# A recommender tower on one core: other orders of pairs in the first chunk, and the third chunk's gathers moved on GpSimd

## What was changed

Layers 1 and 2 of the first chunk get orders of their own. In layer 1 both W pairs (2 and 6) are contracted first; pair 2 is made first, pair 6 fourth. In layer 2, which had the order of the other chunks, pair 3 (W) is made and contracted first. On GpSimd, in the first chunk alone, the four gathers of the third chunk that stood after the low parts of layer 1 now stand between the low parts of pairs 1 and 4 of layer 2, and the four gathers of the fourth chunk, three of which stood before the low part of pair 1 and one after it, all stand after the low part of pair 4. The functions that say which product of a block is made last, and which contraction opens and closes a sum, take the first chunk's order where it applies. Nothing changes in the other 31 chunks.

```diff
-FIRST_MADE = [0, 3, 2, 1, 4, 6, 7, 5]
-FIRST_USE = [2, 0, 3, 6, 1, 4, 5, 7]
+FIRST_MADE = {1: [2, 0, 3, 6, 1, 4, 7, 5], 2: [3, 0, 1, 2, 4]}
+FIRST_USE = {1: [2, 6, 0, 3, 1, 4, 5, 7], 2: [3, 0, 1, 2, 4]}
...
@@ gpsimd, chunk @@
-                early = 0 if starts_at_zero(c) else 1
+                first = starts_at_zero(c)
                 take_low(1, c, s, 0)
                 take_low(1, c, s, 3)
-                gather_two(half, early)
+                if not first:
+                    gather_two(half, 1)
                 take_low(1, c, s, 4)
                 take_low(1, c, s, 7)
-                gather_two(half + early, half - early)
+                if not first:
+                    gather_two(half + 1, 3)
                 if three_ahead:
                     free_buffer(b, next_turn)
                     stage_rows(c + 3, b)
...
                 if three_ahead:
                     rows_there()
-                gather_three(0, 3)
-                take_low(2, c, s, 1)
-                gather_three(3, 1)
-                take_low(2, c, s, 4)
+                if first:
+                    take_low(2, c, s, 1)
+                    gather_two(half, half)
+                    take_low(2, c, s, 4)
+                    gather_three(0, half)
+                else:
+                    gather_three(0, 3)
+                    take_low(2, c, s, 1)
+                    gather_three(3, 1)
+                    take_low(2, c, s, 4)
...
@@ vector, chunk @@
-                order, n = (FIRST_MADE, 6) if first else (MADE[1], 4)
+                order, n = (FIRST_MADE[1], 6) if first else (MADE[1], 4)
...
                 dve.wait_ge(h2_ready, c + 1)
+                if first:
+                    make(2, c, s, 3)
                 make(2, c, s, 0)
...
                 make(2, c, s, 2)
-                make(2, c, s, 3)
+                if not first:
+                    make(2, c, s, 3)
                 make(2, c, s, 4)
...
@@ tensor, chunk @@
-                contract(1, c, s, y1, FIRST_USE if first else USE[1])
+                use = FIRST_USE if first else USE
+                contract(1, c, s, y1, use[1], first=use[1][0], last=use[1][-1])
...
-                contract(2, c, s, y2, USE[2])
+                contract(2, c, s, y2, use[2], first=use[2][0])
```

More of the change, by code:

```diff
@@ L82 @@
            for n in (1, 2) for k in "WPD")
-assert all([g for g in MADE[1] if KIND[1][g] == k] == [g for g in order if KIND[1][g] == k]
-           for order in (FIRST_MADE, FIRST_USE) for k in "WPD")
-assert FIRST_USE[0] == USE[1][0] and FIRST_USE[-1] == USE[1][-1]
+assert all([g for g in MADE[n] if KIND[n][g] == k] == [g for g in order[n] if KIND[n][g] == k]
+           for n in (1, 2) for order in (FIRST_MADE, FIRST_USE) for k in "WPD")
+assert FIRST_USE[1][-1] == USE[1][-1]
 def shift(k, q):
@@ L93, in in_block, with last_made @@
     return g * PAIR // BLOCK
-def last_made(layer, block=None):
-    order = MADE[1] if layer == 1 else MADE[2] + TAIL
+def last_made(layer, block=None, c=None):
+    made = FIRST_MADE if starts_at_zero(c) else MADE
+    order = made[1] if layer == 1 else made[2] + TAIL
     return [g for g in order if block in (None, in_block(g))][-1]
@@ L371, in block_free @@
                     if not first:
-                        g = last_made(2, b)
+                        g = last_made(2, b, c - 2)
                         sp.wait_ge(made[KIND[2][g]], number(2, c - 2, g) + 1)
@@ L553, in pass_on0 @@
                 if not starts_at_zero(c):
-                    g = last_made(1)
+                    g = last_made(1, None, c - 1)
                     act.wait_ge(made[KIND[1][g]], number(1, c - 1, g) + 1)
@@ L761, in hidden1_low, with take_weights_low @@
                                         hid1_high[n][m], ALU.subtract).then_inc(hid1_ready, 1)
+            def take_weights_low(n):
+                dve.wait_ge(high_weights, 1 + n)
+                nc.vector.tensor_tensor(wl[n][:, :, :], wraw[n], wh[n][:, :, :],
+                                        ALU.subtract).then_inc(low_weights, 1)
             def layer1(c, s, turn, pairs):
                 for g in pairs:
-                    if first_of_block(FIRST_MADE if starts_at_zero(c) else MADE[1], g):
+                    if first_of_block((FIRST_MADE if starts_at_zero(c) else MADE)[1], g):
                         dve.wait_ge(xsh_loaded[s % 2][in_block(g)], LOADED * (turn + 1))
@@ L812, in _ @@
             layer0(0, 0, 1)
[L813 to L816, removed]
+            take_weights_low(1)
+            take_weights_low(2)
             dve.wait_ge(low_weights, 3)
@@ L840, in _, with contract @@
         def _(pe):
-            def contract(layer, c, s, y, pairs):
+            def contract(layer, c, s, y, pairs, first=None, last=None):
                 for g in pairs:
                     kind, n, k = KIND[layer][g], number(layer, c, g), slot(layer, c, s, g)
-                    start, stop = g == USE[layer][0], g == (USE[1][-1] if layer == 1 else TAIL_USE[-1])
+                    start, stop = g == first, g == last
                     if kind == "W":
@@ L859, in contract @@
                     for m, (w, z) in enumerate(terms):
-                        last = nc.tensor.matmul(y, w, z, start=start and m == 0,
+                        done = nc.tensor.matmul(y, w, z, start=start and m == 0,
                                                 stop=stop and m == len(terms) - 1)
-                    last.then_inc(used[kind], 1)
+                    done.then_inc(used[kind], 1)
             def layer0(c, s):
@@ L891, in chunk @@
                 wait(pe, kept1_ready, c)
-                contract(1, c, s, y1, FIRST_USE if first else USE[1])
+                use = FIRST_USE if first else USE
+                contract(1, c, s, y1, use[1], first=use[1][0], last=use[1][-1])
                 if not first:
-                    contract(2, c - 1, s - 1, y2, TAIL_USE)
+                    contract(2, c - 1, s - 1, y2, TAIL_USE, last=TAIL_USE[-1])
                 if not last:
@@ L927, in _ @@
                 chunk(c, c % UNROLL)
-            contract(2, CHUNKS - 1, CHUNKS - 1, y2, TAIL_USE)
+            contract(2, CHUNKS - 1, CHUNKS - 1, y2, TAIL_USE, last=TAIL_USE[-1])
             pe.wait_ge(kept1_ready, CHUNKS)
```

## The program it belongs to

```python
for i in range(n_layers):
    B, F, E = x0.shape
    G = h.shape[1]
    z = (x0[:, :, None, :] * h[:, None, :, :]).reshape(B, F * G, E)
    y = jax.nn.relu(jnp.einsum('oc,bce->boe', Ws[i], z) + bs[i][None, :, None])
    if i != n_layers - 1:
        half = y.shape[1] // 2
        x_keep, h = (y[:, :half, :], y[:, half:, :])
    else:
        x_keep, h = (y, y)
    xs.append(x_keep)
return jnp.sum(jnp.concatenate(xs, axis=1), axis=2)
...
h = jnp.maximum(h @ W_top1 + b_top1, 0.0)
h = jnp.maximum(h @ W_top2 + b_top2, 0.0)
y = h @ W_top3
```

## Where the time went without the edit

| | before |
|---|---|
| median of three runs | 953.27 us |
| profiled execution: time, span | 954.04 us, 952.2 us |
| TensorE busy | 925.1 us (97%) |
| VectorE busy | 894.2 us (94%) |
| GpSimd busy | 746.6 us (78%) |
| ScalarE busy | 587.8 us (62%) |
| granted TensorE clock, mean | 0.998 |
| TensorE waited, from 20 us on to 60 us | 2.5, 1.5 (twice, together), 1.3 and 1.3 us |

### Its profile

The page is one execution under the profiler, slowest core; times in us unless marked ns, Lnnn a source line. Parts: engine busy times, 40 slices in busy tenths (PEclk is TensorE's granted clock), DMA queues, the critical chain, the costliest instruction groups (busy, mean ns, idle before and its releaser), DMA issues.

```text
span 952.2 us, 12000 instructions
## 1 busy us (share of the span) xinstructions
PE 925.1 (97%) x3166; PEld 596.0 (63%) x3166; DVE 894.2 (94%) x826; ACT 587.8 (62%) x708; POOL 746.6 (78%) x514
## 2 busy tenths in 40 slices
PE   2889999999999999999999999999999999999999
PEld 1456666666666666666666666666666666666665
DVE  1799999999999999999999999999999999999981
ACT  2466666656666666666665666666566666666654
POOL 6888888888888889888889888888888888865520
PEclk9999999999999999999999999999999999999999
DMA  6845543454455345445534543554445345434000
GB/s 205 324 153 191 195 170 136 181 190 148 158 195 184 132 171 189 156 146 195 192 132 163 189 178 129 191 195 145 151 185 192 126 178 195 169 136 174 1 1 0
DMA packets 44846, 153.37 MB, mean 161 GB/s; under 512 B 10039, under 2 KB 23095, under 8 KB 28568
## 3 DMA queue, kind: packets, MB, share of 16 engines
q1 hardware_dynamic: 34600, 147.97, 41.5%
q0 software_dynamic: 8192, 2.11, 2.8%
q10 hardware_dynamic: 2032, 3.02, 0.9%
HBM read 148.87 MB, written 4.20 MB: 161 GB/s over the span
## 4 chain that ended last, share of the span: by engine, by line
PE 94%; POOL 2%; DMA 1%; DVE 1%; issue 1%; ACT 0%; SPq 0%; ACTq 0%; POOLq 0%
PE banks L860 79%; PE banks L870 11%; POOL gathered L420 1%; PE banks L947 1%; PE banks L884 1%; DMA xsh<-x_scratch 1%; PE banks L876 1%; DVE pfull L716 0%; PE banks L955 0%; PE banks L886 0%; POOL plow L431 0%; DMA base_sb<-in_field_base 0%; DMA gathered<-in_tables,rows_now 0%; DVE whole L716 0%; DMA x_scratch<-gathered 0%
## 5 line engine op out<-in xcount | busy, mean ns | idle before, releaser
L431 POOL TENSOR_TENSOR plow<-pfull,phigh 128x1024 fp32r<-128x1024 f32 x192 | 456.2, 2392 | 99.3 <-ACT phigh L548 98.4
L860 PE MATMUL banks<-whole,w_whole 128*128 128x512 f32 x640 | 296.4, 594 | 2.5 <-DVE whole L716 2.5
L420 POOL DMA_INDIRECT gathered<-in_tables,rows_now x256 | 244.9, 957 | 67.7 <-issue 58.4
L548 ACT CAST phigh<-pfull 128x1024 fp32r<-128x1024 f32 x192 | 201.2, 1048 | 95.9 <-DVE pfull L716 94.1
L548 ACT CAST dhigh<-banks 128x1024 fp32r<-128x1024 f32 x160 | 162.3, 1014 | 144.2 <-DVE banks L716 143.3
L716 DVE TENSOR_TENSOR pfull<-xsh,banks 128x1024 f32<-128x1024 f32 x192 | 232.6, 1212 | 0.6 <-DVE w_low L815 0.6
L716 DVE TENSOR_TENSOR banks<-xsh,banks 128x1024 f32<-128x1024 f32 x160 | 195.9, 1225 | 10.4 <-ACT banks L525 9.2
L725 DVE TENSOR_TENSOR dlow<-banks,dhigh 128x1024 fp32r<-128x1024 f32 x160 | 194.8, 1218 | 1.1 <-ACT dhigh L548 1.1
L716 DVE TENSOR_TENSOR whole<-xsh,banks 128x1024 f32<-128x1024 f32 x160 | 194.0, 1213 | 0.0
L860 PE MATMUL banks<-phigh,w_high 128*128 128x512 f32 x384 | 191.1, 498 | 1.3 <-POOL plow L431 1.3
L860 PEld LDWEIGHTS banks<-whole,w_whole 128*128 128x128 f32 x640 | 121.0, 189 | 106.7 <-issue 95.3
(11 more groups left out here) (60 smaller groups left out, 590.2 us busy)
## 6 DMA issues: line engine op xcount, KB each, us to landing
xsh<-x_scratch SPq DMA_DIRECT2D x127, 1024.0 KB, 6.5
xall<-x_scratch SPq DMA_DIRECT2D x31, 256.0 KB, 3.0
gathered<-in_tables,rows_now POOLq DMA_INDIRECT x256, 3.4
x_scratch<-gathered SPq DMA_DIRECT2D x126, 32.0 KB, 1.5
xsh<-x_scratch SPq DMA_DIRECT2D x2, 512.0 KB, 5.6
wt_sb<-in_wt SPq DMA_DIRECT2D x2, 512.0 KB
pfull<-in_w_split ACTq DMA_DIRECT2D x1, 768.0 KB, 4.8
pfull<-in_w_split ACTq DMA_DIRECT2D x1, 640.0 KB, 5.9
```

Of the source, the lines that this page charges most:

```text
L420: pool.indirect_dma_start(out=gathered[s][:, n * EMBED:(n + 1) * EMBED], out_offset=None, in_=tables, in_offset=bass.IndirectOffsetOnAxis( ...
L431: nc.gpsimd.tensor_tensor(plow[k][:, :, :], pfull[:, k, :, :], phigh[k][:, :, :], ALU.subtract).then_inc(low["P"], 1)
L548: nc.scalar.copy((phigh if kind == "P" else dhigh)[k][:, :, :], full).then_inc(high[kind], 1)
L860: last = nc.tensor.matmul(y, w, z, start=start and m == 0, stop=stop and m == len(terms) - 1)
```

## Forecast, written ahead of the run

The prediction took TensorE as the bound from about 57 us on, with late GpSimd low parts delaying it: 953.3 + 5.5 (next group later) + 1.0 (what follows) = 959.8 us, range 957.8 to 962.3.

## On the chip

The kernel now needs 0.75% more time.

The changed kernel takes 960.77 us (median of four runs, 959.34 to 961.98) beside 953.35 us (953.13 to 954.62) for the kernel before: 1.0075 times as long, with a 95% interval of 1.0061 to 1.009. That is 7.4 us slower; 959.8 was forecast. The profiled execution, the longest of the four (961.98 us), has a span of 960.2 us, 8.0 more than before.

The account below looks back on a forecast made before the run.

Parts of the forecast that it names:

- 5.5 for GpSimd's late row: First to second chunk: TensorE's group after GpSimd's low parts and gathers starts at 78.9 instead of 73.42, 5.5 us later.
- 1.0 for what follows: After that group: 1.0 us added for GpSimd still behind at the second chunk's layer 2 and a low clock after waits.
- TensorE has no idle time from 57 us on: From about 57 us, TensorE has no idle time worth naming, so the first chunk's loss or gain carries to the end.
- layer 1 end about 1.8 us earlier: First chunk, layer 1: the first whole pair, waited for 2.50 us, is made first; layer 1 ends about 1.8 us earlier.
- four gathers filled GpSimd's idle time at the end of layer 1: First chunk: before, four gathers filled GpSimd's idle time while layer 1 ended and h2 was made; now it stays empty.
- GpSimd's row of low parts and gathers: GpSimd, from layer 2's pair 1 low part at 52.1 through the second chunk's low parts: ends at 77.5 instead of 70.84.
- TensorE's next group: TensorE contracts the last pair of GpSimd's row in 1.4 us, then starts this at 78.9 instead of 73.42, 5.5 later.

## Afterwards

### Why the kernel became slower, and where the prediction was right

**Main cause.** The kernel became 7.4 us slower because the change moved gathers on GpSimd's list from a stretch in which that engine had to wait for its next low part anyway to one in which low parts are due. Of the eight gathers seven had stood before the low part of pair 1 of layer 2 in the first chunk, and one between it and the low part of pair 4. A gather takes 1.25 us of GpSimd from start to start. In the changed kernel GpSimd was idle for 8.04 us before the low part of pair 1. The four gathers behind that low part and the four behind the next then made the low part of pair 4 ready at 62.3 us of the span instead of 59.4, and the second chunk's first one at 69.5 instead of 61.8. TensorE waited 4.22 us for the one and 2.25 for the other, where it had waited for neither before. With the gathers put back and the new orders of pairs kept, the kernel took 0.9987 times as long as the one before (0.9977 to 0.9996), and TensorE's waits for GpSimd fell from 8.0 to 2.1 us. So the gathers' places are shown to be the cause of all of the loss, and the orders to give a little (0.4 to 2.2 us by the interval; by the traces, set to the same start, 0.4).

**It is GpSimd that is held, not the data that come late.** Two runs tell this apart. With the third chunk's gathers early and only the fourth chunk's behind the low parts, the kernel was still slower, 1.0052. With the third chunk's gathers as late as in the change and only the fourth chunk's put forward, it was 1.0045 instead of 1.0075, and TensorE's wait for the second chunk's first low part was gone. And behind 30 us of the span neither TensorE nor VectorE ever waits for a DMA in the changed kernel.

The prediction gave 959.8 us as the time before plus 5.5 for GpSimd's late row and 1.0 for what follows. Step by step:

- *TensorE has no idle time from 57 us on in the kernel before, so that a loss in the first chunk is carried to the end.* Right: in the second chunk one and the same group (the tail of layer 2) began 7.96 us later, at 81.38, and the span grew by 8.0.
- *The new order lets layer 1 end about 1.8 us earlier.* Nearly right: layer 0 of the second chunk, which stands right behind it, began at 45.83 instead of 47.16, and 1.6 earlier if the two executions are set to the same start (VectorE's first product of layer 1 at 30.24 and 29.99). Besides the shorter wait the trace shows another gain that this step did not name: from 34 to 38 us the granted clock had been 0.63 and 0.52, and was 1.00 now.
- *Before, four gathers filled GpSimd's idle time at the end of layer 1.* There were more: four, then the low part of a square, then three more (49.11 to 52.59). The sum behind it counts all eight moved gathers, so this costs it nothing.
- *GpSimd's row of low parts and gathers ends at 77.5 instead of 70.84.* Right within 0.3: it ended at 77.78 (73.02 + 4.76), and the low part it began with started at 52.64 where 52.1 was forecast.
- *TensorE's next group then begins 1.4 after the last low part of that row, 5.5 later than before.* This is the step that failed. The last low part of that row was not what TensorE waited for; the first one was. Pair 0 of the second chunk, its first split pair, began at 69.61 instead of 62.87, 6.74 later, and behind it TensorE has seven pairs of its own to contract, 10.55 us at the full clock in the kernel before. 69.61 + 10.55 is 80.2, already past the 78.9 that the last low part would have allowed. So the first late low part set the loss, and that 5.5 came within 1.3 us of 6.74 is in part luck, since it was worked out at a delivery that held up nothing. GpSimd's last low part of layer 1 was ready at 77.8 and TensorE took it up at 79.97.
- *1.0 more, for GpSimd still behind in the second chunk's layer 2 and for a low clock.* The clock was there and the other was not: behind 81 us TensorE had no wait for GpSimd. The granted clock fell to 0.50 (1.2 GHz) after both waits, and the seven pairs took 11.77 us instead of 10.55. With matmuls whose results nobody reads put into the two waits the clock stayed at 1.00 and they took 10.21, and the ratio was 1.0063 instead of 1.0075, with intervals that overlap. The 10.55 and the 10.21 differ because the first of the seven pairs stood right behind another matmul in the kernel before (0.63 us to its second matmul) and behind a wait here (0.34). So the term was 1.2 us set against the kernel before and 1.6 against the run in which the pairs also follow a wait. The sum was 6.74 + 1.22 = 7.96 in the trace; the medians are 7.4 apart.

The low clock behind the first wait cost nothing more, since the second wait took it up: pair 4 of layer 2 and the second chunk's first whole pair took longer, and the wait behind them was 2.25 us. With those unread matmuls in the waits and the clock at 1.00, 4.0 us lay between the end of that whole pair and the next pair's start (64.89 to 68.90).

On the lower clock the records give 0.43 us from one matmul of a split pair to the next (63.43 to 63.86) and 0.23 on the full one (76.02 to 76.25). The Trainium skill, page "TensorE: Matmul & The Clock Gate", section "Wait — 56ns, not 53.3ns?", gives 426.7 ns for 512 columns at 1.2 GHz, with which this agrees, and 215.7 ns at 2.4 GHz, where these matmuls of a rounded fp32 type measured 0.23 us: the measurement decides here.

A gather is 0.95 us of GpSimd in the records, and in the kernel before it landed 3.4 us after its issue (median). The Trainium skill, page "Perfetto Trace Analysis", section "DMA Instruction — SWDGE (GPSIMD)", says that the record of such a transfer ends when GpSimd's cores have written the last descriptor, not when the data have moved. This trace agrees: the next instruction of GpSimd starts 0.97 us after a gather's start (66.23 to 67.20), long before a landing could be.

### What to carry to other kernels

A transfer that GpSimd issues is work on GpSimd's own list: count it (here 1.25 us each) and put it where that engine waits anyhow, not in front of what TensorE needs next. When a row of deliveries comes late, set each delivery against the consumer's own work behind it: the first late one may bind and not the last. After waits of TensorE like those here (1.83, 2.25 and 4.22 us), allow for a lower clock behind them, but count it only where no further wait takes it up.

### What the runs showed of the hardware beyond expectation

A plain fp32 matmul of 512 columns took 0.86 us at the full clock: where unread fp32 matmuls followed a whole pair directly, its two began at 63.17 and the next ones at 64.89, 1.72 us later. Where a split pair follows, its first record begins early, and the start-to-start time of a whole pair (1.31 us, 74.07 to 75.38 in the changed kernel) looks shorter than what it holds TensorE for. And a wait of only 1.83 us was followed by the low clock in the kernel with the new orders alone (0.62 from 56 to 60 us), while a wait of 1.30 us at nearly the same place in the kernel before was followed by 1.00.

The mean clock of an execution of the kernel before was 1.000 in nine of the 22 timed beside the experiments (952.78 to 953.94 us) and 0.998 in thirteen (953.73 to 955.71). So the low stretch of a trace is perhaps not in each execution; with one trace of each kernel this is not shown.
